# Residual sums as identity matmuls in the products' own groups, side stages in new places, and a last stage that sums four parts behind

## The diff under test

- h, s and f: the residual is added on TensorE. The group of products that makes a tile in PSUM gets one more matmul, with the identity as stationary operand and the residual tile as moving one; the three pairs of sums on VectorE are gone. The statistics and the normalisation read the sums in PSUM. For h the rows of the normalised x are loaded before the products (`load_h`, now issued from the stage `pre`).
- Waits that follow from it: x's transposes, which write the same banks, wait for h's normalisation; the products of the feed-forward block wait for the s that GpSimd has scaled.
- Places: nearly all lists `at` have new numbers, and several pieces are cut finer (q, k, the projections, d1 and d2 on TensorE, statistics on VectorE, the gelus on ScalarE).
- Last stage: sums and stores run four parts behind (`LAG = 4`) instead of two; of every four parts VectorE adds three and GpSimd one; ScalarE normalises all parts in place in SBUF, and the PSUM buffers are gone.

```diff
--- before.py
+++ after.py
@@ -318,6 +318,12 @@
         POST_IN += [(d2_row[:, :], t["d2_b"].partition_broadcast(P)), (s[:, 0, :], t["ln1_b"].partition_broadcast(P))]
 
         SLOTS = 3
+
+        def tiles_of(rows_t):
+            return [rows_t[:, tile, :] for tile in range(TT)]
+
+        def tiles_in(banks):
+            return [banks[tile // 2][:, (tile % 2) * D:(tile % 2 + 1) * D] for tile in range(TT)]
 
...
@@ -370,7 +376,7 @@
                     .then_inc(bc_loaded[half][k % ring], 16)
 
             def pre(b, par):
-                at = iter((2, 16, 52, 64, 95))
+                at = iter((0, 24, 80, 83, 90, 90))
...
                 sp.sem_inc(carried_sp, 1)
-                sp.wait_ge(*post_dve.at("h_sum", b - 2))
+                sp.wait_ge(*post_dve.at("h_stats", b - 2))
                 sp.sem_inc(carried_sp, 1)
                 sp.dma_start(xn_v[par], xin[:, :, :]).then_inc(xn_stored, 16)
...
                         load_rows(b, par, k, half)
+                yield next(at)
+                if not isinstance(b, int) or b > 0:
+                    load_h(b - 1, 1 - par)
+
+            def load_h(b, par):
+
+                sp.wait_ge(*post_pe.at("fl", b - 1))
+                sp.sem_inc(carried_sp, 1)
+                sp.wait_ge(xn_stored, 16 * (b + 1))
+                sp.sem_inc(carried_sp, 1)
+                sp.dma_start(h[:, :, :], xn_v[par]).then_inc(xn_loaded, 16)
 
             def scan(b, par, *stages):
                 def rows(k):
...
             def post(b, par, more):
-                at = iter((4, 52))
-                yield next(at)
-                sp.wait_ge(*post_dve.at("s_sum", b - 1))
-                sp.sem_inc(carried_sp, 1)
-                sp.wait_ge(xn_stored, 16 * (b + 1))
-                sp.sem_inc(carried_sp, 1)
-                sp.dma_start(h[:, :, :], xn_v[par]).then_inc(xn_loaded, 16)
+                at = iter((0, 59))
+                yield next(at)
+                if isinstance(b, int) and b == S - 1:
+                    load_h(b, par)
                 yield next(at)
                 sp.wait_ge(x1_stored, 16 * (b + 1))
                 sp.sem_inc(carried_sp, 1)
@@ -424,7 +438,7 @@
                 sp.dma_start(x_res[:, :, :], x_v[b]).then_inc(xr_loaded, 16)
...
             def pre(b, par):
-                at = iter((11, 16, 67, 69, 70, 73))
+                at = iter((6, 18, 77, 85, 94, 95))
...
             def post(b, par, more):
-                at = iter((13, 19, 22, 34, 37, 41, 53, 53, 61, 70))
+                at = iter((16, 30, 32, 37, 42, 45, 45, 54, 54, 59, 69, 82))
                 yield next(at)
...
                 power(post_pool, "q", rq, ssq[:, :], EPS * EPS, ALU.max, b)
+                yield next(at)
...
             def late(b):
-                at = iter((0, 1, 18, 20, 22, 27, 29, 43, 43, 45, 45, 45, 45, 48, 51))
+                at = iter((4, 6, 24, 26, 30, 32, 34, 46, 47, 47, 47, 50, 50, 50, 50))
...
             def pre(b, par):
-                at = iter((10, 14, 17, 17, 19, 19, 25, 36, 43, 43, 48, 55, 59, 59, 59, 60, 61, 62, 65, 66, 69, 92))
+                at = iter((7, 12, 18, 23, 24, 24, 37, 40, 47, 47, 47, 49, 57, 57, 64, 66, 66, 66, 66, 67, 76, 77, 91, 95))
...
                     if c == 0:
-                        act.wait_ge(*post_pe.at("m1", b - 2))
+                        act.wait_ge(*post_pe.at("m3", b - 2))
...
             def post(b, par, more):
-                at = iter((12, 20, 35, 35, 35, 35, 37, 53, 64, 73, 76, 86, 95))
+                at = iter((21, 24, 32, 35, 36, 39, 46, 60, 73, 82, 84, 95, 95, 95, 95))
                 yield next(at)
                 act.wait_ge(*post_pool.at("h_shift", b))
-                normalise(h, h, r, shift).then_inc(post_act.did("h_normed"), 1)
+                normalise(h, tiles_in(RB), r, shift).then_inc(post_act.did("h_normed"), 1)
...
                 act.wait_ge(*post_pool.at("s_shift", b))
-                normalise(s, s, r, shift).then_inc(post_act.did("s_normed"), 1)
+                normalise(s, tiles_in(PB), r, shift).then_inc(post_act.did("s_normed"), 1)
...
                 for j in range(KF):
-                    if j % 4 == 0:
+                    if j % 2 == 0:
                         yield next(at)
...
             def late(b):
-                at = iter((22, 25, 25, 30, 36, 42))
+                at = iter((25, 27, 33, 38, 40, 45))
...
-            def token_major(srcT, w, K, tiles=range(TT), banks=PB):
-
-                for tile in tiles:
-                    for c in range(K):
-                        last = pe.matmul(banks[tile // 2][:, (tile % 2) * D:(tile % 2 + 1) * D],
-                                         srcT[:, c, tile * P:(tile + 1) * P], w[:, c, :], start=c == 0, stop=c == K - 1)
+            def token_major(srcT, w, K, tile, banks=PB, residual=None):
+
+                dst = tiles_in(banks)[tile]
+                for c in range(K):
+                    last = pe.matmul(dst, srcT[:, c, tile * P:(tile + 1) * P], w[:, c, :], start=c == 0,
+                                     stop=residual is None and c == K - 1)
+                if residual is not None:
+                    last = pe.matmul(dst, ident[:, :], residual[:, tile, :], start=False, stop=True)
                 return last
 
             def pre(b, par):
-                at = iter((20, 25, 25, 25, 36, 38, 46, 46, 47, 49, 52, 52, 55, 55))
+                at = iter((17, 21, 23, 33, 42, 43, 44, 49, 49, 52, 53, 60, 61, 61))
                 yield next(at)
                 pe.wait_ge(*pre_act.at("x_normed", b))
+                pe.wait_ge(*post_act.at("h_normed", b - 2))
                 if not isinstance(b, int) or b >= 2:
                     pe.wait_ge(*post_act.at(f"gelu{KF - 1}", b - 3))
                 turn(xin, RB).then_inc(pre_pe.did("xT"), 1)
...
@@ -928,24 +947,32 @@
                     pe.wait_ge(post_weights_in, 16 * len(POST_IN))
 
             def post(b, par, more):
-                at = iter((1, 2, 24, 26, 26, 44, 48, 54, 61, 67, 76, 78, 83, 84, 88))
-                for half in range(2):
+                at = iter((0, 3, 3, 3, 25, 29, 29, 36, 37, 45, 50, 59, 60, 74, 76, 77, 88, 90, 90, 92, 93, 95, 95, 95, 95))
+                for tile in range(TT):
                     yield next(at)
-                    if half == 0:
+                    if tile == 0:
                         pe.wait_ge(*scan_y.at(KI - 1, b))
                         if isinstance(b, int) and b == 0:
                             pe.wait_ge(*pre_act.at("z3", 1))
-                    token_major(u[par], out_w, KI, (2 * half, 2 * half + 1), RB).then_inc(post_pe.did(f"m{half}"), 1)
+                    if tile == 0:
+                        pe.wait_ge(xn_loaded, 16 * (b + 1))
+                    token_major(u[par], out_w, KI, tile, RB, h).then_inc(post_pe.did(f"m{tile}"), 1)
                 yield next(at)
                 pe.wait_ge(*post_act.at("h_normed", b))
                 pe.wait_ge(*late_dve.at("f_normed", b - 1))
                 turn(h, PB).then_inc(post_pe.did("hT"), 1)
-                yield next(at)
-                pe.wait_ge(*post_act.at("hT", b))
-                token_major(F, q_w, KD).then_inc(post_pe.did("q"), 1)
+                for tile in range(TT):
+                    if tile % 2 == 0:
+                        yield next(at)
+                    if tile == 0:
+                        pe.wait_ge(*post_act.at("hT", b))
+                    last = token_major(F, q_w, KD, tile)
+                last.then_inc(post_pe.did("q"), 1)
                 yield next(at)
                 pe.wait_ge(*post_dve.at("q_sum", b))
                 for m in range(KD):
+                    if m:
+                        yield next(at)
                     for c in range(KD):
                         last = pe.matmul(PB[m][:, :], k_w[:, c, m * P:(m + 1) * P], F[:, c, :],
                                          start=c == 0, stop=c == KD - 1)
...
-                pe.wait_ge(*post_act.at("proj_g", b))
-                token_major(kT, proj_g, KD).then_inc(post_pe.did("hs"), 1)
+                for tile in range(TT):
+                    if tile % 2 == 0:
+                        yield next(at)
+                    if tile == 0:
...
+                last.then_inc(post_pe.did("hs"), 1)
                 yield next(at)
                 pe.wait_ge(*post_pool.at("t_li", b))
                 turn(tb, PB).then_inc(post_pe.did("tT"), 1)
-                yield next(at)
-                pe.wait_ge(*post_act.at("tT", b))
-                token_major(F, fl_w, KD).then_inc(post_pe.did("fl"), 1)
+                for tile in range(TT):
+                    if tile % 2 == 0:
+                        yield next(at)
+                    if tile == 0:
+                        pe.wait_ge(*post_act.at("tT", b))
+                        pe.wait_ge(*post_pool.at("h_fl", b))
+                    last = token_major(F, fl_w, KD, tile, PB, h)
+                last.then_inc(post_pe.did("fl"), 1)
                 yield next(at)
```

(131 more changed lines are left out.)

14 lines of the change are left out of this document (7 added, 7 removed).

## The computation

```python
def _forward(input_tensor, ...):
    m = _mamba(input_tensor, ...)            # scan over 512 rows, 512 channels x 16 states
    h = _layernorm(m + input_tensor, ln0_g, ln0_b)
    q = gelu(_l2norm(h @ q_w.T + q_b, -1))
    k = _l2norm(h @ k_w.T + k_b, -1)
    qw = q @ w_g * D_MODEL ** (-0.5)
    G = (_l2norm(qw, 1) * q).sum(1)
    hs = G[:, None, :] * k @ proj_w.T + proj_b
    hs = hs * _layernorm(h, lni_g, lni_b) @ fl_w.T + fl_b
    h2 = _layernorm(hs + h, ln1_g, ln1_b)
    f = gelu(h2 @ d1_w.T + d1_b) @ d2_w.T + d2_b
    return _layernorm(f + h2, ln2_g, ln2_b)

x = x + _layernorm(_forward(_layernorm(x), ...))
x = x + _layernorm(_L0_ffn_ref(_layernorm(x), ...))    # router, 8 experts, sum of both choices
```

## Baseline

| | us |
|---|---|
| median of 3 runs | 6323.98 (6304.99 to 6331.19) |
| the profiled execution | 6312.81 |
| its span in the profile | 6311.1 |
| TensorE matmul busy | 5337.9 (85%) |
| VectorE busy | 5058.4 (80%) |
| GpSimd busy | 4465.4 (71%) |
| ScalarE busy | 3688.4 (58%) |

### Profiler output for the unedited kernel

How to read it: one execution, slowest core, us unless ns; L and a number is a source line. 1 busy time by engine, 2 the same in 40 slices (tenths; PEclk the granted TensorE clock), 3 DMA queues, 4 the chain that set the end, 5 groups by cost and what they waited for, 6 DMA issues and landing times. The chain is left out here.

```text
span 6311.1 us, 71449 instructions
## 1 busy us (share of the span) xinstructions
PE 5337.9 (85%) x16896; PEld 2976.5 (47%) x16896; DVE 5058.4 (80%) x6651; ACT 3688.4 (58%) x6370; POOL 4465.4 (71%) x3013
## 2 busy tenths in 40 slices
PE   5788888888888888988888888888898888749990
PEld 2344444444444444444444444444444444436660
DVE  5888989998889899898888999988898898612224
ACT  5566666666666666666666666666666665321114
POOL 3677777777777777777777777777777777523446
PEclk8899999999999999999999999999999999869995
DMA  7876666666666666666666666666665666405556
GB/s 223 277 244 228 227 229 228 235 226 219 223 220 226 222 222 223 220 226 222 224 217 227 218 218 216 220 212 218 218 219 201 222 220 213 145 27 119 122 109 220
DMA packets 486058, 1316.23 MB, mean 209 GB/s; under 512 B 54687, under 2 KB 194976, under 8 KB 485552
## 3 DMA queue, kind: packets, MB, share of 16 engines
q1 hardware_dynamic: 441424, 1242.65, 58.4%
q0 software_dynamic: 30720, 34.17, 3.0%
q10 hardware_dynamic: 13408, 34.08, 1.4%
HBM read 1189.94 MB, written 138.02 MB: 210 GB/s over the span
## 5 line engine op out<-in xcount | busy, mean ns | idle before, releaser
L529 POOL TENSOR_TENSOR st<-st,C_rows 128x1024 f32<-128x1024 f32 x1024 | 2478.7, 2427 | 520.1 <-DVE st L1111 509.9
L1111 DVE TENSOR_TENSOR_SCAN st<-dA,drive 128x1024 f32<-128x1024 f32 x1024 | 2338.9, 2284 | 242.4 <-PE y L920 117.1
L920 PE MATMUL y<-st,ident 128*128 128x512 f32 x4096 | 1974.4, 620 | 171.6 <-POOL st L529 168.4
L745 ACT ACTIVATE dA<-delta,a_neg 128x511 f32<-128x511 f32 x2048 | 1367.8, 712 | 706.8 <-DVE st L1111 698.1
L920 PEld LDWEIGHTS y<-st,ident 128*128 128x128 f32 x4096 | 793.3, 199 | 1193.7 <-issue 865.4
L1084 DVE TENSOR_TENSOR drive<-du,B_rows 128x1024 f32<-128x1024 f32 x1024 | 1260.2, 1231 | 107.5 <-DVE du L1079 20.7
L889 PE MATMUL pre_bank<-e_abs,in_w 128*128 128x512 f32 x1024 | 587.9, 715 | 86.2 <-DVE u L1061 78.1
L866 PE MATMUL post_bank<-d_w,gT 128*128 128x256 f32 x2048 | 464.2, 383 | 30.3 <-issue 29.6
L617 POOL DMA_INDIRECT expert_in<-tb,idx x256 | 271.8, 1062 | 264.0 <-DVE idx L1266 190.7
L866 PEld LDWEIGHTS post_bank<-d_w,gT 128*128 128x128 f32 x2048 | 391.9, 192 | 129.0 <-issue 77.1
L1427 POOL DMA_INDIRECT token_rows<-O,dest_i x128 | 198.1, 1547 | 307.2 <-DVE O L1474 219.9
(11 more groups left out here) (210 smaller groups left out, 8048.9 us busy)
## 6 DMA issues: line engine op xcount, KB each, us to landing
B_rows<-bc_rows SPq DMA_DIRECT2D x1024, 512.0 KB
C_rows<-bc_rows SPq DMA_DIRECT2D x1024, 512.0 KB, 5.1
expert_in<-zeros ACTq DMA_DIRECT2D x22, 768.0 KB, 5.5
X<-expert_in SPq DMA_DIRECT2D x32, 528.0 KB, 4.8
xin<-in_x SPq DMA_DIRECT2D x32, 512.0 KB, 6.9
xn_rows<-xin SPq DMA_DIRECT2D x32, 512.0 KB, 3.3
token_rows<-zeros SPq DMA_DIRECT2D x32, 512.0 KB, 7.4
h<-xn_rows SPq DMA_DIRECT2D x32, 512.0 KB, 7.8
```

Source lines behind the costliest of these rows:

```text
L529: pool.tensor_tensor(tile[:, :, :], tile[:, :, :], bc[1][k % ROWS[1]][:, :, :], ALU.mult)\
L745: return act.activation(dA[k % 2][:, j, 1:L], delta[par][:, c, 1:L], ACT.Exp, scale=a_neg[:, c, n:n + 1])
L920: last = pe.matmul(Y[:, :], ident[:, :], st[k % RING][:, j, :], start=False, stop=pair == CU - 1 and j == 1)
L1111: dve.tensor_tensor_scan(st[k % RING][:, :, :].rearrange("p a l -> p (a l)"), dA[k % 2][:, :, :].rearrange("p a l -> p (a l)"), DR[:, :, : ...
```

## Expected

VectorE (89%) and TensorE (88%) were taken to limit the scan nearly equally. 6324 - 126 (sums) + 43 (products) - 47 (places) - 20 (last stage) = 6174 us; predicted 6175 us, range 6060 to 6305.

## On the chip

Change in run time: -1.5%.

The changed kernel takes 6220.69 us (median; 6217.81 to 6223.44) against 6323.04 us before: a ratio of 0.9845, 95% interval 0.9829 to 0.986, so 1.5% faster. That is about two thirds of the 149 us that were forecast, and inside the range.

What follows compares the result with a forecast made beforehand.

Steps and rivals of the forecast that it cites:

- The step that two engines limit the kernel nearly equally between 200 and 5300 us: In the scan over the 32 sequences, VectorE is busy 4555.86 of 5100 us (89%) and TensorE 4498.36 (88%).
- The step that removing the sums gains 126 us: Between VectorE's recurrences: the sums of h, s and f go, saving 3.9 us a sequence, 126 us over 32.
- The step that twelve products add 2.7 us a sequence to TensorE, 85 us, of which half comes back, 43 us: On TensorE: twelve identity products of 256 columns at 0.22 us each; half of their 85 us lengthens the kernel.
- The step that the new places cut a fifth of the recurrences' waits and so gain 47 us: In the scans: of 198.8 us of recurrence waits in 27 sequences a fifth goes, gaining 47 us over 32.
- The step that the last stage gives 20 us: Last stage: longer lag and VectorE taking three of four sums relieve GpSimd; 20 of 125 us go before transfers bound it.
- The rival of 6440 us: In the scans: TensorE pays 85 us plus 4 us more waiting a sequence, VectorE's savings idle; about 6440 us; slower 0.13.

## Review

### Why the prediction held in direction and missed in size

**Main cause.** The kernel is 1.5% faster because the sums of h, s and f left VectorE at places where TensorE could take them, and by 16 us because of the last stage. With the whole change in place, but VectorE adding zeros where the sums had been (six instructions a sequence of their size), it took 6312 us instead of 6221, so taking the sums off VectorE is worth 91 us. Putting the products on TensorE cost nothing as long as VectorE is that full: with the new places and the new last stage, but VectorE making the sums and no identity products, the kernel took 6313 us. Between these two kernels TensorE's work rose by 5.3 us a sequence; 1.8 us of that came out of its idle time, and 3.5 us were given back because less of its busy time ran at half clock.

Neither half of the change gains in the scans alone. The kernel of 6313 us is no faster than before (6316 in those runs), although it has the new last stage. With the new sums and the new last stage but the old places the kernel took 6450 us, 2.1% slower. A second dose of the same products, added to the changed kernel, costs 111 us (6332). That price belongs to a kernel whose VectorE is free of the sums; what the first dose costs there was not measured.

**The step that two engines limit the kernel nearly equally between 200 and 5300 us: right.** After the change VectorE is busy 90.0% and TensorE 90.5% of that stretch, and work added to either costs about two thirds of its length (91 of 131 us on VectorE; 111 us of 5.1 us x 32 = 163 us on TensorE).

**The step that removing the sums gains 126 us: right in kind, the size nearer 91 us.** Zeros of the same size, added back on VectorE, cost 91 us.

**The step that twelve products add 2.7 us a sequence to TensorE, 85 us, of which half comes back, 43 us: mis-sized by a factor of two.** The row that was read, 7.07 us for x32, counts instructions, and a float32 product is two of them. The change's trace has 24 identity records a sequence, and one product of 256 columns holds TensorE for 0.43 us, as the start times of TensorE's timeline after the change show:

```profile
3068.75 0.59 PE L885 MATMUL pre_bank<-h,ident 128*128 128x256 f32 x2
3069.18 1.89 PE L882 MATMUL pre_bank<-out_w,u 128*128 128x256 f32 x8
3070.91 0.59 PE L885 MATMUL pre_bank<-h,ident 128*128 128x256 f32 x2
```

From 3068.75 to 3069.18 us is one product, so twelve take 5.2 us a sequence and 165 us in all, not 85. TensorE's work at full clock did rise by 4.8 us a sequence, 141.8 to 146.6. The Trainium skill, FP8 and Floating Point Precision, section TensorE Precision Notes, gives true FP32 as four passes through the array. The trace agrees: 0.43 us at a granted clock of 1.00 is about 1030 cycles of 2.4 GHz for 256 columns, four each. The full 165 us do not show in the time: against the kernel before, TensorE's idle time fell by 4.4 us a sequence (19.55 to 15.15) and what half clock cost it by 2.4 (8.2 to 5.8), and 4.8 less these two is the 2.0 us by which the period fell.

Sums and products together were forecast at 126 less 43, a gain of 83 us, and gained 92 at the new places (6313 to 6221). That agreement is luck: the products were twice as long as was taken, the sums worth less, and the products were charged nothing there instead of half.

**The step that the new places cut a fifth of the recurrences' waits and so gain 47 us: this step failed, and most of what is missing from the forecast lies here.** The waits did fall, by 51.8 us in 27 sequences (198.8 to 147.0), but others took their place. The two sums that make delta, the step size that each scan needs first, grew from 1199 to 3360 ns each, 4.3 us a sequence, because they now come when GpSimd has just begun a sum of its own; and the drives wait 83.0 us instead of 10.9 for B rows, whose loads stand in SyncE's queue behind loads of C rows that wait for GpSimd. The forecast counted the wait that would shrink and none that would appear. Without the moved sums the places gained nothing: 6313 us against 6316, 16 us of the last stage included. Nor have they a price of their own to add to the others. With the sums on VectorE they are worth nothing; with the products on TensorE they are worth up to 230 us (6450 to 6221), of which the one piece that could not be put back exactly may be some 55. The forecast added terms that depend on each other.

**The first theory after the result fell too.** It was that delta's lengthened sums and the late B rows are what is missing. Removing them singly brought nothing. With delta's sums at other slots they took 1199 ns again and the kernel 6322 us: VectorE came earlier to the last gate (the product of y with the gate that ends a sequence's scan) and waited 212.2 us there for y instead of 6.2. With the B rows freed (83.0 to 3.4 us of waiting) it took 6233 us, and the recurrences' wait for y rose from 89.8 to 137.8 us. In both, waiting moved to TensorE's y. In the first, pieces of ScalarE, GpSimd and VectorE were moved at once, so it does not show what delta's 4.3 us would be worth with the gate moved as well; that was not tried.

**The step that the last stage gives 20 us: nearly right.** It gave 15.6 us, 130.8 to 115.2.

**The rival of 6440 us, in which TensorE pays 85 us for the products and waits 4 us more a sequence at the new places while VectorE's saving turns into idle time: not what happened, and its terms do not give its figure.** 6324 + 85 + 128 is 6537 us, or 6517 with the 20 us of the last stage. At the new places TensorE's idle time fell, 19.55 to 15.15 us. It was the kernel with the new sums at the old places that took 6450 us, with the recurrences' wait for y at 287.0 us against 95.9; that the two figures are close is chance.

**Open:** which of the many new places makes the room on TensorE, and how much of the time the granted clock causes by itself. The traces show only the sums.

### What to carry to other kernels

When two engines are both near 90%, work moved from one to the other is worth what the giver is charged for it only if the taker has room at that very place; time the move with the old order and the new order, since here either alone gained nothing or lost. Price an added matmul by the start times of its neighbours in the trace, and see whether the count in a row is of instructions or of products. A wait that is removed from a full pipeline can come back under another name, as it did here twice; before it is counted as a gain, see which engine would be waited for next.

### What the runs showed of the hardware

In these traces, of two elementwise instructions, one on VectorE with both inputs in SBUF and one on GpSimd, the one that began second was held. In the changed kernel VectorE's sum of delta and e_abs, due 0.06 us after a GpSimd sum of 2.34 us had begun, took 3.36 us; in the kernel before it began first and took 1.20 us, and the GpSimd product that began just behind it took 3.25 instead of 2.4 us. Timeline of the kernel before:

```profile
3071.66 1.20 DVE L1066 SCALAR_TENSOR_TENSOR delta<-delta,e_abs 128x1024 f32<-128x1024 f32 x1
...
3071.83 3.25 POOL L529 TENSOR_TENSOR st<-st,C_rows 128x1024 f32<-128x1024 f32 x1 [1.24 <-DVE st L1111]
```

The Trainium skill, SBUF — State Buffer, section Who interferes with whom, says that a VectorE instruction with two SBUF inputs contends with a GpSimd instruction that reads SBUF and that the order of issue decides who is held. Both traces agree: 3.36 us is what was left of GpSimd's 2.34 and VectorE's own 1.1. In the changed kernel VectorE's drive, which has one of its two inputs (du) in PSUM, was not held: it took 1.23 us at 3050.84 us, 0.03 us after a GpSimd product of 2.36 us had begun.

TensorE's granted clock fell to half behind a wait of a few microseconds. Timeline and windows of TensorE after the change, one place in one sequence (the windows' columns: length, busy us, clock, DMA share, GB/s):

```profile
2969.83 3.58 PE L1055 MATMUL post_bank<-emb,F 128*128 128x8 f32 x16 [4.49 <-ACT F L855]
```

```profile
2955.00:2965.00 10.00, 7.48 (x24) 1.00 0.55 206
2965.00:2970.00 5.00, 0.51 (x2) 0.88 0.63 204
2970.00:2979.00 9.00, 9.00 (x23) 0.50 0.67 227
2979.50:2990.00 10.50, 10.50 (x50) 1.00 0.18 56
```

After 4.49 us without work the next 9 us, fully busy, ran at 0.50, which is 1.2 GHz, and then at 2.4 again. Over a sequence this state lasted 17.21 us before and 12.94 us after the change, and the busy part of it cost some 8 and 6 us of TensorE's time. It counts in what added work costs: of the 5.3 us a sequence that the identity products brought to TensorE while VectorE still made sums of that size, 3.5 us were given back by less time at half clock.
